# Written-out expert tiles, the x copies between the relu halves, and two landing places for raw weights

**Trace summary.** The page is one execution under the profiler, slowest core; times in us unless marked ns, Lnnn a source line. Parts: engine busy times, 40 slices in busy tenths (PEclk is TensorE's granted clock), DMA queues, the critical chain, the costliest instruction groups (busy, mean ns, idle before and its releaser), DMA issues. The chain is left out here.

```text
span 1071.8 us, 23396 instructions
## 1 busy us (share of the span) xinstructions
PE 944.4 (88%) x6116; PEld 830.2 (77%) x6117; DVE 623.5 (58%) x1357; ACT 523.5 (49%) x952; POOL 388.8 (36%) x360
## 2 busy tenths in 40 slices
PE   7899999989499989999898467999669999999994
PEld 6457789989388868888788356999658888898884
DVE  7834556788356656565554366678735555555542
ACT  5233544453066656565564145554336545655631
POOL 3110002166335555445343322246515334324421
PEclk9999999999699999999999789999879999999998
DMA  9900011322846776757555390612446444434221
GB/s 368 363 1 1 20 40 35 113 78 87 270 148 161 232 233 182 203 146 241 139 165 148 94 392 1 217 58 87 126 172 192 117 115 142 107 79 136 40 38 26
DMA packets 82896, 147.70 MB, mean 138 GB/s; under 512 B 7697, under 2 KB 66449, under 8 KB 78737
## 3 DMA queue, kind: packets, MB, share of 16 engines
q1 hardware_dynamic: 57008, 115.42, 30.4%
q0 software_dynamic: 14016, 19.41, 10.2%
q10 hardware_dynamic: 11808, 12.10, 4.0%
HBM read 119.21 MB, written 27.69 MB: 137 GB/s over the span
## 5 line engine op out<-in xcount | busy, mean ns | idle before, releaser
L1765 PE MATMUL PS<-w2hi,hThi 128*128 (+1 forms) x608 | 179.9, 296 | 1.2 <-issue 1.1
L1767 PE MATMUL PS<-w2hi,hTlo 128*128 (+1 forms) x608 | 173.2, 285 | 0.0
L1766 PE MATMUL PS<-w2lo,hThi 128*128 (+1 forms) x608 | 173.2, 285 | 0.0
L1403 DVE TENSOR_TENSOR hrow<-PS,b_bc 128x512 f32<-128x512 f32 x152 | 101.4, 688 | 79.9 <-PE PS L1740 45.2
L1738 PE MATMUL PS<-w1hi,xThi 128*128 (+1 forms) x312 | 132.5, 425 | 13.8 <-DVE xTlo L1376 9.3
L1550 PE MATMUL PS<-Xhi,Uhi 128*128 128x256 f32 x512 | 130.0, 292 | 11.9 <-ACT Uhi L677 7.8
L1059 DVE TENSOR_TENSOR Ulo<-AT,Uhi 128x1024 fp32r<-128x1024 f32 x86 | 105.0, 1227 | 53.6 <-ACT Uhi L677 53.2
L573 POOL TENSOR_TENSOR w2lo<-raw,w2hi 128x1024 f32 (+1 forms) x44 | 108.0, 2517 | 61.8 <-issue 40.2
L1551 PE MATMUL PS<-Xlo,Uhi 128*128 128x256 f32 x512 | 125.1, 282 | 0.0
L1740 PE MATMUL PS<-w1hi,xTlo 128*128 (+1 forms) x312 | 125.0, 401 | 0.0
L1739 PE MATMUL PS<-w1lo,xThi 128*128 (+1 forms) x312 | 124.6, 399 | 0.0
(11 more groups left out here) (203 smaller groups left out, 1809.4 us busy)
## 6 DMA issues: line engine op xcount, KB each, us to landing
raw<-in_L_ffn_W_dram SPq DMA_DIRECT2D x48, 1024.0 KB, 4.9
AT<-in_adj_dram SPq DMA_DIRECT2D x32, 1024.0 KB, 14.8
b_bc<-in_L_ffn_b_dram SPq DMA_DIRECT2D x24, 512.0 KB, 5.6
xg<-xs_d ACTq DMA_DIRECT2D x82, 144.0 KB
R<-in_x_dram SPq DMA_DIRECT2D x8, 512.0 KB, 4.1
xs_d<-dummy SPq DMA_DIRECT2D x26, 144.0 KB, 2.8
b_bc<-in_L_ffn_b_dram SPq DMA_DIRECT2D x24, 128.0 KB, 5.9
out_dram<-R SPq DMA_DIRECT2D x16, 128.0 KB, 1.7
```

Source lines behind the costliest of these rows:

```text
L1403: dve.tensor_tensor(hrow[:, b * BANK:(b + 1) * BANK], PS[:, H_PS[b], :], bias, ALU.add).then_inc(S(f"h_biased{l}"), 1)
L1765: pe.matmul(yp, hThi[:, k, :], hi, start=(k == 0), stop=False)
L1766: pe.matmul(yp, hThi[:, k, :], lo, start=False, stop=False)
L1767: ins = pe.matmul(yp, hTlo[:, k, :], hi, start=False, stop=(k == HC - 1))
```

**Starting point.**

| | before |
|---|---|
| time, median of 3 | 1072.4 us (1071.42 to 1079.01) |
| the profiled execution: its time, its span | 1073.51 us, 1071.8 us |
| granted TensorE clock, mean | 0.958 |
| TensorE matmul busy | 944.4 us (88%) |
| VectorE, ScalarE, GpSimd busy | 623.5, 523.5, 388.8 us |
| `down`, first of its three matmuls a piece (608 of them) | 179.9 us, 296 ns each |
| `up`, first of its three matmuls a piece (312 of them) | 132.5 us, 425 ns each |

**Computes.**

```python
x = x + gnn0(layernorm(x), adj)          # two normalized graph convolutions, N=2048, D=256
x = x + ffn0(layernorm(x))               # 16 experts, top 2, relu, H=1024, then a layer norm
x = x + gnn1(layernorm(x), adj)          # relu(A_norm @ x @ W)
x = x + ffn1(layernorm(x))               # 8 experts, top 2, exact gelu, H=1024
# both ffn, for each token and each of its two experts e:
h = relu(x @ W1[e] + b1[e])              # gelu in the second
ex = h @ W2[e] + b2[e]
out = out + score[e] * ex
```

**Modification.** The loops over tiles are written out on all four engines: 30 tiles with constant numbers (TensorE, ScalarE and VectorE keep the table's values from tile to tile), then the tiles beyond 32 in nested conditions, each inside the one before. ScalarE copies the next tile's x between the two halves of the relu instead of after them. The raw weights get two places that experts take in turn; a load waits for the split of the expert two before, and the loads of experts 2 and on wait until routing has sent its rows, because the second place lies on buffers of the routing. The loads use constant addresses.

```diff
@@ -171,8 +170,17 @@
         assert end <= shared + 4 * SLOT
 
         cur[0] = shared
-        raw1 = in_set("raw1", [P, KD, H], F32)
-        raw2 = in_set("raw2", [P, HC, D], F32)
+        raw = in_set("raw", [P, 2, KD * H + HC * D], F32)
+        raw1 = raw[:, 0, 0:KD * H].rearrange("p (k h) -> p k h", k=KD)
+        raw2 = raw[:, 0, KD * H:].rearrange("p (c d) -> p c d", c=HC)
+        assert cur[0] <= shared + 4 * SLOT
+
+        def raw1_at(e, k):
+            return raw[:, ds((e + 1) % 2, 1), k * H:(k + 1) * H].rearrange("p a h -> p (a h)")
+
+        def raw2_at(e, q):
+            return raw[:, ds((e + 1) % 2, 1), KD * H + 4 * q * D:KD * H + (4 * q + 4) * D].rearrange("p a d -> p (a d)")
+
         cur[0] = shared + 4 * SLOT
         w1hi = in_set("w1hi", [P, 2, KD, H], F32R)
         w1lo = in_set("w1lo", [P, 2, KD, H], F32R)
@@ -350,12 +358,16 @@
 
                 def load(e, slot):
 
-                    sp.wait_ge(S("w1_split"), W1_HI[l] + KD * e)
-                    sp.dma_start(raw1[:], w1v[:, ds(e, 1), :, :].rearrange("p a k h -> p (a k) h")).then_inc(S("w1_in"), 16)
-                    sp.dma_start(b1_bc[:, slot, :], B1[l][ds(e, 1), :].to_broadcast([P, H])).then_inc(S("w1_in"), 16)
-                    sp.wait_ge(S("w2_split"), W2_HI[l] + 2 * e)
-                    sp.dma_start(raw2[:], w2v[:, ds(e, 1), :, :].rearrange("p a c d -> p (a c) d")).then_inc(S("w2_in"), 16)
-                    sp.dma_start(b2_bc[:, slot, :], B2[l][ds(e, 1), :].to_broadcast([P, D])).then_inc(S("w2_in"), 16)
+                    sp.wait_ge(S("w1_in"), W_IN[l] + 32 * (e - 1) + 16)
+                    sp.wait_ge(S("w1_split"), W1_HI[l] + KD * max(e - 1, 1))
+                    sp.dma_start(raw[:, (e + 1) % 2, 0:KD * H].rearrange("p (k h) -> p k h", k=KD),
+                                 w1v[:, e, :, :]).then_inc(S("w1_in"), 16)
+                    sp.dma_start(b1_bc[:, slot, :], B1[l][e:e + 1, :].to_broadcast([P, H])).then_inc(S("w1_in"), 16)
+                    sp.wait_ge(S("w2_in"), W_IN[l] + 32 * (e - 1) + 16)
+                    sp.wait_ge(S("w2_split"), W2_HI[l] + 2 * max(e - 1, 1))
+                    sp.dma_start(raw[:, (e + 1) % 2, KD * H:].rearrange("p (c d) -> p c d", c=HC),
+                                 w2v[:, e, :, :]).then_inc(S("w2_in"), 16)
+                    sp.dma_start(b2_bc[:, slot, :], B2[l][e:e + 1, :].to_broadcast([P, D])).then_inc(S("w2_in"), 16)
 
                 sp.wait_ge(S("lo_free"), ROWS[l] + 2 * NT)
                 sp.dma_start(b1_bc[:, 0, :], B1[l][0:1, :].to_broadcast([P, H])).then_inc(S("b_in"), 16)
@@ -365,11 +377,15 @@
                 for e in range(E):
                     row = sp.value_load(pad_row[0:1, e:e + 1], min_val=0, max_val=(E * REGION - 1) * P)
                     sp.dma_start(xs_d[l][ds(row, P), :], dummy[:]).then_inc(S(f"pad_first{l}" if e == 0 else f"pad_next{l}" if e < 4 else f"pad_rest{l}"), 16)
-                for e in range(2, 4):
-                    load(e, e)
-                with sp.Fori(1, E // 4) as q:
-                    for s in range(4):
-                        load(q * 4 + s, s)
+                sp.wait_ge(S("routed"), l + 1)
+                sp.wait_ge(S(f"xs_out{l}"), 16 * 2 * NT)
+                sp.wait_ge(S(f"xs_end{l}"), 16)
+                sp.wait_ge(S(f"sum_in{l}"), 16 * (NT + 1))
+                sp.wait_ge(S(f"pad_first{l}"), 16)
+                sp.wait_ge(S(f"pad_next{l}"), 16 * 3)
+                sp.wait_ge(S(f"pad_rest{l}"), 16 * (E - 4))
+                for e in range(2, E):
+                    load(e, e % 4)
 
             for n in range(NT):
                 sp.wait_ge(S("xn_r"), n + 1)
@@ -593,23 +609,21 @@
                 pool.wait_ge(S(f"sum_in{l}"), 16 * (NT + 1))
                 tile(0, 1, second=True)
                 pool.wait_ge(S("routed"), l + 1)
-                for n in range(2 * PEEL[l]):
-                    tile(1 + n // 2, n % 2)
-                with pool.Fori(1 + PEEL[l], SURE[l] // 2, 2) as first_pair:
-                    for n in range(4):
-                        tile(first_pair + n // 2, n % 2)
-
-                with pool.Fori(0, RUNS[l]) as r:
-                    run_used = pool.value_load(table[0:1, 1, ds(r * (2 * RUN) + SURE[l], 1)], min_val=0, max_val=1)
-                    with pool.If(run_used == 1):
-                        with pool.Fori(0, RUN) as i:
-                            pair = r * RUN + SURE[l] // 2 + i
-                            used = pool.value_load(table[0:1, 1, ds(pair * 2, 1)], min_val=0, max_val=1)
-                            with pool.If(used == 1):
-                                for odd in range(2):
-                                    tile(pair, odd)
-                            pool.nop()
+                for t in range(2, SURE[l]):
+                    tile(t // 2, t % 2)
+
+                def more(pair):
+
+                    if pair == SURE[l] // 2 + RUN * RUNS[l]:
+                        return
+                    used = pool.value_load(table[0:1, 1, 2 * pair:2 * pair + 1], min_val=0, max_val=1)
+                    with pool.If(used == 1):
+                        for odd in range(2):
+                            tile(pair, odd)
+                        more(pair + 1)
                     pool.nop()
+
+                more(SURE[l] // 2)
                 pair = pool.value_load(last[0:1, l:l + 1], min_val=SURE[l] // 2 - 1, max_val=SURE[l] // 2 + RUN * RUNS[l] - 1)
                 scatter(pair, 1)
                 pool.sem_inc(S("scattered"), 1)
@@ -888,13 +902,13 @@
 
                 def split1_dyn(e, k):
                     act.wait_ge(S("w1_in"), W_IN[l] + 32 * (e + 1) + 16)
-                    act.activation(w1hi[:, ds((e + 1) % 2, 1), k, :].rearrange("p a h -> p (a h)"), raw1[:, k, :],
+                    act.activation(w1hi[:, ds((e + 1) % 2, 1), k, :].rearrange("p a h -> p (a h)"), raw1_at(e + 1, k),
                                    ACT.Copy).then_inc(S("w1_hi"), 1)
 
                 def split2_dyn(e, q):
                     act.wait_ge(S("w2_in"), W_IN[l] + 32 * (e + 1) + 16)
                     act.activation(w2hi[:, ds((e + 1) % 2, 1), 4 * q:4 * q + 4, :].rearrange("p a c d -> p (a c) d"),
-                                   raw2[:, 4 * q:4 * q + 4, :], ACT.Copy).then_inc(S("w2_hi"), 1)
+                                   raw2_at(e + 1, q), ACT.Copy).then_inc(S("w2_hi"), 1)
 
                 def x_hi(t, odd):
                     act.wait_ge(S(f"xt_done{l}"), t + 1)
@@ -922,10 +936,11 @@
                         act.activation(gate_col[:, odd:odd + 1], side[:, ds((t % XB) * SIDE + GATE - D + e, 1)], ACT.Copy).then_inc(S("gate_col"), 1)
                         act.wait_ge(S("gate_col"), t + 1)
                     for b in range(HB):
+                        if b == HB - 1:
+                            x_hi(t + 1, 1 - odd)
                         act.wait_ge(S(f"h_biased{l}"), HB * t + b + 1)
                         act.activation(hrow[:, b * BANK:(b + 1) * BANK], hrow[:, b * BANK:(b + 1) * BANK],
                                        func, scale=gate_col[:, odd:odd + 1] if l == 0 else 1.0).then_inc(S(f"h_act{l}"), 1)
-                    x_hi(t + 1, 1 - odd)
                     seen = (look(act, l, t + 1), (e, opens)) if ahead else None
 
                     if first:
@@ -968,26 +983,21 @@
                 tile(0, 0, first=True)
                 tile(0, 1)
                 seen = None
-                for n in range(2 * PEEL[l]):
-                    seen = tile(1 + n // 2, n % 2, seen=seen)
-                with act.Fori(1 + PEEL[l], SURE[l] // 2, 2) as first_pair:
-                    seen = None
-                    for n in range(4):
-                        seen = tile(first_pair + n // 2, n % 2, seen=seen, ahead=n < 3)
-
-                with act.Fori(0, RUNS[l]) as r:
-                    run_used = act.value_load(table[0:1, 1, ds(r * (2 * RUN) + SURE[l], 1)], min_val=0, max_val=1)
-                    with act.If(run_used == 1):
-                        with act.Fori(0, RUN) as i:
-                            pair = r * RUN + SURE[l] // 2 + i
-                            used = act.value_load(table[0:1, 1, ds(pair * 2, 1)], min_val=0, max_val=1)
-                            with act.If(used == 1):
-                                seen = None
-                                for odd in range(2):
-                                    seen = tile(pair, odd, seen=seen, ahead=odd == 0)
-                            act.nop()
+                for t in range(2, SURE[l]):
+                    seen = tile(t // 2, t % 2, seen=seen, ahead=True)
+
+                def more(pair, seen):
+
+                    if pair == SURE[l] // 2 + RUN * RUNS[l]:
+                        return
+                    used = act.value_load(table[0:1, 1, 2 * pair:2 * pair + 1], min_val=0, max_val=1)
+                    with act.If(used == 1):
+                        for odd in range(2):
```

(34 more changed lines are left out.)

**Effect.** The edit saved 2.8% of the run time.

| | before | after |
|---|---|---|
| time, median | 1074.63 us (1071.42 to 1079.01) | 1043.46 us (1043.37 to 1047.86) |
| the profiled execution: its time, its span | 1073.51 us, 1071.8 us | 1047.86 us, 1046.2 us |
| granted TensorE clock, mean | 0.958 | 0.958 |
| instruction packets fetched by DMA (the two instruction queues) | 31 + 33 | 60 + 75 |

The ratio of the times is 0.9717 (95% interval 0.967 to 0.9765): 31 us less, 2.8%.

A forecast was written before the change was run, and what follows sets the result against it. TensorE was taken to bound both expert layers, with only its gaps recoverable: 9 + 4 + 1 - 1 = 13 us, from 1072.4 to 1059 us, with 1045 to 1073 us in 8 of 10 cases.

The forecast's parts named there:

- The mechanism that the prediction named: At turns of the four-tile loop, fourteen in two expert layers, every engine jumps back and reads its registers anew.
- the 11.9 us: TensorE's ten issue waits before the turn of x, 8.7 and 3.2 us by layer; written-out code was to regain some 9.
- The copy of x between the relu halves: Waits for the low part of x, 4.9 and 2.6 us, after an expert's split; 1 us of 7.5 counted as gain.
- the argument that the turn of h needs the second relu half: Second relu half ends some 0.4 us later, giving back nearly all of the 0.34 us that this tile waited.
- The two raw places: Two landing places for weights start the load one expert earlier, removing the W1 wait; 4 us counted as gain.
- The wait of 4.2 us for the low part of W1: TensorE's one such wait, in the first expert layer, read as a weight load that came late behind the split.
- The fear that long code must be fetched and costs 0.3 us a tile: Four engines' long code, 76 tiles: 23 us lost, kernel at 1082 us; slower by over 1% had chance 0.10.
- The charge of 1 us for the loads of experts 2: These loads go out just when the first x tiles are fetched, which may cost 1 us.

**Why the prediction was right or wrong.**

The direction was right and the size was not: 13 us were forecast (1059 us, 1045 to 1073) and 31 us came (1043.46 us, just below the range).

- **The main cause is the written-out loops**, 25 of the 31 us: with them alone the kernel took 1050.9 us against 1076.3 us. The mechanism that the prediction named (engines turn back and read registers anew) is right. The step that failed is the size of this term: the prediction took the 11.9 us for which TensorE waited for "issue" ten times before the turn of x, read them as turns of the four-tile loop, and counted 9. First, the waits are not mostly such turns: the turns have five of them with 3.5 us, and edges of the nested loops beyond tile 31 have five with 8.4 us. The edges (entries, turns and ends) of the nested loops are only six, but a tile there took up to 10.73 us instead of 6.71, and they hold about half: with only the main loop written out the kernel took 1061.1 us. Second, TensorE is only one of two ways to the next tile: bias, relu and the turn of h run through VectorE and ScalarE, whose loops stop them just as well. Where they held the edge, the list of TensorE's waits has no "issue" for it: after the second layer's tile 7 the tile took 8.00 us instead of 6.71, and TensorE's wait in it was 1.08 us for a relu half. With the loops written out on TensorE alone the kernel gained 0.3% and its waits for a relu half grew from 5.0 to 11.3 us; on the three others alone it gained 0.5%, on all four 2.3%. Third, a gap's row is shorter than what the tile loses: after tile 7 of the first layer TensorE waited 0.77 us and the tile took 1.35 us longer than after the change. Behind three gaps of TensorE at such edges (1.10, 1.64 and 2.03 us) the granted clock also fell to its lower level, 1.2 GHz, in the trace before and not after; by an estimate from tiles in which it did not fall, that cost 1 to 2 us each time.
- **What an edge consists of**: with the code written out, but the table read anew as often as the loops did, the kernel took 1061.1 us against 1074.8 us. Some 9 of the 25 us (4 to 14, by the intervals) are thus reads of some 0.3 us and the register work behind each; the rest goes with the loops and conditions themselves, and was not taken apart.
- **The copy of x between the relu halves was counted as 1 us and is worth some 5 to 9**: alone it gave 9.3 us, of which some may be clock (two falls to the lower level of the trace before are missing in its trace, and one is new), and on top of the loops 6.8 us (5.2 by the ratios). Here too a step failed, the argument that the turn of h needs the second relu half and so gives back nearly all that the earlier copy wins: TensorE turns h in two halves, and the first half needs only the first relu. The later second relu is partly hidden behind that, so that in a tile after an opening one TensorE reached its product with W1 1.07 us after taking h and not 1.27 us. Some twenty such tiles became some 0.2 to 0.3 us shorter, and the first tile of each layer 0.5 to 0.65 us.
- **The two raw places were counted as 4 us and are worth nothing that can be measured**: without them, loops and copy took 1044.1 us, with them 1043.5 us. The wait of 4.2 us for the low part of W1, which the prediction read as a late load, is 4.3 us after the change. It was not a late load: ScalarE had read the first half of that W1 at 383.38 us and came to the second only at 387.63 us, behind its own work for the tile, with VectorE's low part behind that. Two landing places don't change this order.
- **The fear that long code must be fetched and costs 0.3 us a tile** did not come true. Instruction packets rose from 64 to 135, and TensorE ran tile after tile in 6.71 us, the undisturbed time of both kernels (start of one turn of h to the next). The Trainium skill, "Runtime: NRT & Kernel Launch", section "Instruction fetch mechanics", says that a sequencer fetches its next block of code by DMA while it executes the present one, mostly hidden, and that a taken branch to code outside its two blocks stalls. The first half agrees with this trace. For the second no run here shows such a stall: between 405 and 540 us the looped kernel made four turns on each engine with two instruction packets in all, and the turns cost their time all the same.
- The charge of 1 us for the loads of experts 2 beside the first fetches of x, against the gains, does not show: TensorE's waits for fetched x tiles are 12.2 us before and 9.5 us after.

**What to carry to other kernels.**

Measure a loop's cost by the period of the work at its edges against the period inside it, on the engine that bounds the kernel, and not by the waits called "issue" of that engine: what the other engines lose at their turns reaches it under other names. Loops that keep several engines in step have to be written out on all of them; here TensorE alone gained 0.3%, the three others alone 0.5%, and all four 2.3%. Look at the rare nested loops and conditions at the end of a stage as well as at the hot one, and at what each body reads anew because registers don't cross its edge.

**What the runs showed of the hardware that was not expected.**

The same stop of an engine cost anything from nothing to all of it: ScalarE stood for 2.73 us at the turn after tile 7 and for 2.69 us at the one after tile 15, and the tile took 8.57 us at the first and 6.82 us at the second. In the first layer the dear turns (7, 11, 19, 27) are those at a tile after one that opens an expert; in the second layer the turn after its tile 19 (8.63 us) is of the same kind, and those after its tiles 7 and 23 cost 1.3 us, at tiles that open an expert themselves. The turns away from openings (15, 23 and the second layer's 11, 15 and 27) cost at most 0.15 us. That the engines have no lead over each other around an opening would explain it, but was not tested.

Leaving the main loop and entering the nested one held TensorE at issue for 2.76 us. The clock did not always answer such a gap alike. After a stop of 2.76 us it stayed at full level in the kernel before (10.59 us for the tile); in the kernel with the copy of x alone, after 2.75 us at the same place, it fell to the lower level, 0.86 granted over the tile, which took 11.78 us. Behind a gap of 1.10 us it fell in the kernel before.
